# Three product-key memory heads held in SBUF and five gathered, with the stair of counts made in the token layout by 16-bit integers

**Trace summary.** How to read it: one execution, slowest core, us unless ns; L and a number is a source line. 1 busy time by engine, 2 the same in 40 slices (tenths; PEclk the granted TensorE clock), 3 DMA queues, 4 the chain that set the end, 5 groups by cost and what they waited for, 6 DMA issues and landing times.

```text
span 16184.1 us, 279816 instructions
## 1 busy us (share of the span) xinstructions
PE 10829.1 (67%) x67106; PEld 8344.5 (52%) x67874; DVE 11807.8 (73%) x53533; ACT 9044.6 (56%) x25210; POOL 12208.5 (75%) x12420
## 2 busy tenths in 40 slices
PE   4666666766666666766666666666766666666666
PEld 3455555555455555555555555555555455455554
DVE  6777777777777777777777777777777777777775
ACT  3555555555555555555555555555555555555554
POOL 5777777777777777777777777777777777777776
PEclk8777777777777777777777777777777777777776
DMA  2222222222222222222222222222222222222222
GB/s 54 52 52 52 53 53 52 52 53 53 53 52 53 53 53 52 52 53 53 53 52 53 53 53 52 53 52 53 52 53 53 53 52 53 53 53 52 52 53 45
DMA packets 422131, 848.60 MB, mean 52 GB/s; under 512 B 217152, under 2 KB 219328, under 8 KB 420032
## 3 DMA queue, kind: packets, MB, share of 16 engines
q0 software_dynamic: 399360, 816.06, 23.1%
q1 hardware_dynamic: 20928, 11.72, 0.3%
HBM read 822.79 MB, written 4.19 MB: 51 GB/s over the span
## 4 chain that ended last, share of the span: by engine, by line
POOL 75%; issue 24%; DVE 0%; PE 0%; POOLq 0%; ACT 0%; DMA 0%; DVEq 0%; ACTq 0%; SPq 0%
POOL kv L511 74%; POOL feat L495 1%; DVEq L1067 0%; POOLq L509 0%; DMA params_sb<-params 0%; DVE newton L1084 0%; POOLq L409 0%; POOLq L520 0%; DVE rstd L1086 0%; DVE picked L1286 0%; ACT kv L722 0%; DMA feat<-feature_table,feat_idx 0%; POOLq L503 0%; PE bank L832 0%; PE bank L872 0%
## 5 line engine op out<-in xcount | busy, mean ns | idle before, releaser
L511 POOL DMA_INDIRECT kv<-memory_table,rows x12288 | 12087.1, 984 | 3804.6 <-issue 3744.3
L722 ACT ACTIVATE kv<-kv,weight 128x128 f32<-128x128 f32 x12288 | 3836.2, 396 | 906.5 <-DMA kv<-memory_table,rows 906.5
L1036 PE MATMUL bank<-table,wgt 128*128 128x128 f32 x16384 | 2356.1, 291 | 0.1
L1036 PEld LDWEIGHTS bank<-table,wgt 128*128 128x128 f32 x16384 | 2180.3, 206 | 39.5
L977 PE MATMUL bank<-idx_b,sel_rank 16*128 16x512 bf16 x1024 | 576.4, 563 | 2414.5 <-DVE hot L1341 2263.4
L702 ACT ACTIVATE wgt<-bank 128x512 f32<-128x512 f32 x2048 | 1222.6, 597 | 1324.3 <-PE bank L1005 877.3
L531 ACT ACTIVATE cnt_rep<-bank 128x256 f32<-128x256 f32 x1024 | 392.4, 383 | 2806.2 <-PE bank L978 2806.1
L689 ACT ACTIVATE short<-bank,short_col 128x512 bf16<-128x512 f32 x2048 | 1404.4, 686 | 269.7 <-PE bank L993 269.7
L977 PEld LDWEIGHTS bank<-idx_b,sel_rank 16*128 16x128 bf16 x1024 | 100.2, 98 | 2707.8 <-issue 2692.6
L1001 PE MATMUL bank<-s_hi,sel 128*128 128x256 bf16 x4096 | 1183.0, 289 | 45.1 <-ACT wgt L702 44.8
L1001 PE MATMUL bank<-s_lo,sel 128*128 128x256 bf16 x4096 | 1186.6, 290 | 0.0
(11 more groups left out here) (290 smaller groups left out, 23767.6 us busy)
## 6 DMA issues: line engine op xcount, KB each, us to landing
kv<-memory_table,rows POOLq DMA_INDIRECT x12288
out<-h SPq DMA_DIRECT2D x128, 32.0 KB
feat<-feature_table,feat_idx POOLq DMA_INDIRECT x128, 3.3
params_sb<-params SPq DMA_DIRECT2D x1, 1901.0 KB, 9.7
kv<-params SPq DMA_DIRECT2D x1, 1280.0 KB, 5.6
tok_i<-tokens SPq DMA_DIRECT2D x1, 64.0 KB, 9.4
table<-memory_table SPq DMA_DIRECT2D x1, 0.5 KB, 23.2
```

The source lines that it names most:

```text
L511: pool.indirect_dma_start(kv[:, h, t, :], None, memory_table, bass.IndirectOffsetOnAxis(rows[k][:, h, t:t + 1], 0)).then_inc(kv_landed[h], 16)
L722: ins = nc.scalar.activation(kv[:, h, t, :], kv[:, h, t, :], ACT.Copy, scale=weight[k][:, h, t:t + 1])
L1036: ins = mm(ps_acc[:, h * T:(h + 1) * T], wgt[u % 2][:, j, h, :], table[:, h, c, :], start=(c == 0 and h == 0), stop=(c == CHUNKS - 1), ski ...
```

**Old kernel.**

| | before |
|---|---|
| median of 3 runs | 16184.06 us |
| profiled execution, its own time and span | 16184.1 us |
| GpSimd (POOL) busy | 12208.5 us (75%) |
| VectorE (DVE) busy | 11807.8 us (73%) |
| TensorE (PE) busy | 10829.1 us (67%) |
| ScalarE (ACT) busy | 9044.6 us (56%) |
| chain that ended last | POOL 75%, issue 24% |
| DVE waits that end on PE lines 796, 823, 827, 1051 | 500.3, 477.3, 395.3, 361.8 us |
| granted PE clock, 8020 to 8060 us | 0.50 |
| granted PE clock, 8080 to 8110 us | 1.00 |

**Computes.**

```python
sim = jnp.einsum('pbnhd,pkhd->pbnhk', q, pk_keys)
scores, idx = jax.lax.top_k(sim, 16)                    # both sides
index = idx[0][..., :, None] + idx[1][..., None, :] * 64 # 16 x 16 pairs
score = scores[0][..., :, None] + scores[1][..., None, :]
final_scores, pk_idx = jax.lax.top_k(score, 16)
kv_scores = jax.nn.softmax(final_scores, axis=-1)
k = jnp.einsum('bnhk,bnhkd->bnhd', kv_scores, keys_table[ind])
v = jnp.einsum('bnhk,bnhkd->bnhd', kv_scores, values_table[ind])
# causal attention over the tokens with q, k, v, then "@ Wo"
```

**Modification.**

`DENSE` goes from 2 to 3, so `GATHERED` from 6 to 5. A unit is now one chunk with its three heads (384 columns), 32 units in place of 16 of 512 columns. Only head 2 is summed by TensorE; VectorE still sums four heads. The eight steps over ranks, with their one-hot tiles, are gone; VectorE builds the stair per token with 16-bit integers and a tree of minima, and TensorE turns it over once. The ticks of the weave are set anew.

```diff
-DENSE = 2
+DENSE = 3
-BY_TENSOR = (2, 3)
+BY_TENSOR = (2,)
-UNIT = 512 // (DENSE * T)
-UNITS = CHUNKS // UNIT
+SLOTS = DENSE
+UNITS = CHUNKS * DENSE // SLOTS
-MIXER_PACE = 2.4
+MIXER_PACE = 1.95
-HEAD_TICKS = 17.42
+HEAD_TICKS = 18.0
-AFTER_PACE = 1.88
+AFTER_PACE = 1.52
-UNIT_TICK = 35
-PER_UNIT = 3
+UNIT_TICK = 11
+PER_UNIT = 2.29
...
 # select, VectorE, at its end
+                V.scalar_tensor_tensor(marks[:, 0, :, :], top_f[:, GATHERED:HEADS, :], float(KEY_STEP), partners_n[:, :, :],
+                                       ALU.mult, ALU.add)
+                V.scalar_tensor_tensor(marks[:, 1, :, :], top_f[:, HEADS + GATHERED:GROUPS, :], float(KEY_STEP),
+                                       par("ranks_left").rearrange("p (h r) -> p h r", h=DENSE), ALU.mult, ALU.add)
+                done()
+                shape = [T, DENSE, KEYS, TOP]
+                for side in range(2):
+                    V.tensor_tensor(gaps, marks[:, side, :, :].unsqueeze(2).to_broadcast(shape),
+                                    key_steps[:, :, :].unsqueeze(1).to_broadcast(shape), ALU.subtract)
+                    done()
+                    V.tensor_tensor(best8.bitcast(U16), gaps[:, :, :, 0:8].bitcast(U16), gaps[:, :, :, 8:16].bitcast(U16), ALU.min)
+                    done()
+                    yield 101 + 3 * side
+                    V.tensor_tensor(best4[side], best8[:, :, :, 0:4].bitcast(U16), best8[:, :, :, 4:8].bitcast(U16), ALU.min)
+                done()
+                both4 = low16[:, 0:2 * quarter].rearrange("p (s i r) -> p s i r", s=2 * DENSE, i=KEYS)
+                V.tensor_tensor(best2, both4[:, :, :, 0:2], both4[:, :, :, 2:4], ALU.min)
+                done()
+                V.tensor_tensor(best1, best2[:, :, :, 0], best2[:, :, :, 1], ALU.min)
+                done()
+                by_side = best1.rearrange("p (s h) i -> p s h i", s=2)
+                for side in range(2):
+                    ins = V.scalar_tensor_tensor(stair_tok[:, :, side, :], by_side[:, side, :, :], float(KEY_STEP),
+                                                 by_side[:, side, :, :], ALU.is_lt, ALU.mult)
                 ins.then_inc(dense_in_ready, 1)
...
 # dense, VectorE
-                for c in range(RANK_PAIRS):
...
-                    V.scalar_tensor_tensor(hot[c % 2][:, 0, :], ps_s[:, 0:DT], par("iota_key"), cnt_rep[c % 2][:, :],
-                                           ALU.is_equal, ALU.mult)
-                    V.tensor_scalar(hot[c % 2][:, 1, :], ps_s[:, DT:2 * DT], par("iota_key"),
-                                    par("rank_weight")[:, c:c + 1], ALU.is_equal, ALU.mult).then_inc(hot_ready, 1)
...
 # dense, TensorE
+                for h in range(DENSE):
+                    mm(ps_s[:, h * T:(h + 1) * T], stair_tok[:, h, :, :].rearrange("p s k -> p (s k)"), ident_b[:, :],
+                       start=True, stop=True)
...
-                        mm(ps_s[:, 0:2 * DT], pick, idx_b[:, :], start=True, stop=True)
-                        mm(ps_d[:, 0:DT], pick, cnt_b[:, :], start=True, stop=True).then_inc(rank_ready, 1)
...
-                    for j in range(UNIT):
-                        c = u * UNIT + j
-                        for h in range(DENSE):
-                            ins = mm(ps_acc[:, h * T:(h + 1) * T], wgt[u % 2][:, j, h, :], table[:, h, c, :],
-                                     start=(c == 0 and h == 0), stop=(c == CHUNKS - 1), skip_group_check=True)
+                    for j in range(SLOTS):
+                        c, h = divmod(u * SLOTS + j, DENSE)
+                        ins = mm(ps_acc[:, h * T:(h + 1) * T], wgt[u % 2][:, j, :], table[:, h, c, :],
+                                 start=(c == 0 and h == 0), stop=(c == CHUNKS - 1), skip_group_check=True)
```

More of the change, by code:

```diff
@@ L24 @@
 U32 = mybir.dt.uint32
+I16 = mybir.dt.int16
+U16 = mybir.dt.uint16
 BF16 = mybir.dt.bfloat16
@@ L34 @@
 GROUPS = 2 * HEADS
-DENSE = 2
+DENSE = 3
 GATHERED = HEADS - DENSE
 CHUNKS = KEYS * KEYS // 128
-BY_TENSOR = (2, 3)
+BY_TENSOR = (2,)
 BY_VECTOR = [h for h in range(GATHERED) if h not in BY_TENSOR]
-UNIT = 512 // (DENSE * T)
-UNITS = CHUNKS // UNIT
-RANK_PAIRS = TOP // 2
-MIXER_PACE = 2.4
-MIXER_START = 0.61
-AFTER_START = -0.22
-SELECT_PACE = 0.9
-SELECT_START = 0
[L49 to L52, removed]
-HEAD_TICKS = 17.42
+SLOTS = DENSE
+UNITS = CHUNKS * DENSE // SLOTS
+MIXER_PACE = 1.95
+MIXER_START = 0.5
+AFTER_START = -0.2
+SELECT_PACE = 0.73
+SELECT_START = 0
+SCALE_TICK = 11.6
+HEAD_TICKS = 18.0
 SCALE_PACE = 0.8
-SUM_AFTER = 16.13
+SUM_AFTER = 13.1
 SUM_PACE = 1.04
-DENSE_END = 90.07
-AFTER_PACE = 1.88
-RANK_TICKS = 2.64
-UNIT_TICK = 35
-PER_UNIT = 3
-AFTER_WEIGHTS = 3
-ROWS_AFTER = 1.0
+DENSE_END = 88.0
+AFTER_PACE = 1.52
+UNIT_TICK = 11
+PER_UNIT = 2.29
+AFTER_WEIGHTS = 2.3
+ROWS_AFTER = 0.8
 DKEY = D // 2
-PICK_HEADS = GATHERED // 2
+PICK_HEADS = (GATHERED + 1) // 2
 CAND = [TOP // (i + 1) for i in range(TOP)]
@@ L78, with strips @@
 LOG1P_TERMS = 8
+KEY_STEP = 32
+def strips(u):
+    at, out = u * SLOTS, []
+    while at < (u + 1) * SLOTS:
+        c, h = divmod(at, DENSE)
+        heads = min(DENSE - h, (u + 1) * SLOTS - at)
+        out.append((c, h, heads, (at - u * SLOTS) * T))
+        at += heads
+    return out
 def param_layout():
@@ L84, in param_layout @@
         ("ident", T, T), ("causal", T, T), ("cand_base", NCAND, T), ("head_offset", GATHERED * TOP, T),
-        ("iota_expert", EXPERTS, T), ("ones_row", T, 1), ("iota_key", 1, 128), ("rank_weight", RANK_PAIRS, 128),
+        ("iota_expert", EXPERTS, T), ("ones_row", T, 1), ("iota_key", KEYS, T), ("ranks_left", DENSE * TOP, T),
         ("w_ig", 128, 128), ("b_ig", 1, 128), ("w_visit", D, VISIT), ("b_visit", 1, D),
@@ L204, in build_program @@
         einv = [sb(f"einv{k}", [T, HEADS]) for k in range(2)]
-        idx_raw = sb("idx_raw", [T, 2, DENSE, TOP])
         weight = [sb(f"weight{k}", [T, GATHERED, TOP]) for k in range(2)]
@@ L211, in build_program @@
         sel = sb("sel", [128, KEYS, KEYS], BF16)
-        sel_rank = sb("sel_rank", [TOP, TOP, KEYS], BF16)
-        to_key = sb("to_key", [128, 2, 128], BF16)
+        ident_b = sb("ident_b", [128, 128], BF16)
+        key_steps = sb("key_steps", [T, KEYS, TOP], I16)
+        marks = sb("marks", [T, 2, DENSE, TOP], I16)
         cand3 = sb("cand3", [T, DENSE, NCAND])
@@ L217, in build_program @@
         sd = sb("sd", [T, DENSE, 128])
-        idx_b = sb("idx_b", [TOP, 2 * DT], BF16)
-        cnt_b = sb("cnt_b", [TOP, DT], BF16)
+        stair_tok = sb("stair_tok", [T, DENSE, 2, KEYS], BF16)
         s_hi = sb("s_hi", [128, DT], BF16)
@@ L223, in build_program @@
         s_r1 = sb("s_r1", [128, DT])
-        s_r2 = sb("s_r2", [128, DT])
-        cnt_rep = [sb(f"cnt_rep{k}", [128, DT]) for k in range(2)]
-        hot = [sb(f"hot{k}", [128, 2, DT], BF16) for k in range(2)]
         stair = sb("stair", [128, DT], BF16)
-        short = sb("short", [128, UNIT * DT], BF16)
+        short = sb("short", [128, SLOTS * T], BF16)
         push_down = sb("push_down", [128, 128], BF16)
         short_col = sb("short_col", [128, 1])
-        wgt = [sb(f"wgt{k}", [128, UNIT, DENSE, T]) for k in range(2)]
+        wgt = [sb(f"wgt{k}", [128, SLOTS, T]) for k in range(2)]
+        half = DENSE * KEYS * TOP
+        spare16 = picked[:, :, :, :].rearrange("p h k c -> p (h k c)").bitcast(I16)
+        gaps = spare16[:, 0:half].rearrange("p (h i r) -> p h i r", h=DENSE, i=KEYS)
+        best8 = spare16[:, half:half + half // 2].rearrange("p (h i r) -> p h i r", h=DENSE, i=KEYS)
+        low16 = scores2[:, :, :].rearrange("p g k -> p (g k)").bitcast(U16)
+        quarter = half // 4
+        best4 = [low16[:, s * quarter:(s + 1) * quarter].rearrange("p (h i r) -> p h i r", h=DENSE, i=KEYS) for s in range(2)]
+        best2 = spare16[:, 0:quarter].bitcast(U16).rearrange("p (s h i r) -> p (s h) i r", s=2, h=DENSE, i=KEYS)
+        best1 = spare16[:, quarter:quarter + quarter // 2].bitcast(U16).rearrange("p (s h i) -> p (s h) i", s=2, h=DENSE)
         kk = sb("kk", [T, HEADS, D])
@@ L337, in build_program @@
         selectors_ready = sem("selectors_ready")
+        scores_used = sem("scores_used")
         dense_in_ready = sem("dense_in_ready")
@@ L341, in build_program @@
         split_ready = sem("split_ready")
[L342 to L346, removed]
         unit_ready = sem("unit_ready")
@@ L585, in select @@
                     act.wait_ge(params_landed, 16)
-                    act.wait_ge(dense_in_ready, count)
+                    act.wait_ge(scores_used, count)
                 for s in range(2):
@@ L673, in dense @@
                 act.wait_ge(denseT_ready, n)
-                copy(idx_b[:, :], ps_s[0:TOP, 0:2 * DT])
-                copy(cnt_b[:, :], ps_d[0:TOP, 0:DT])
-                copy(s_hi[:, :], ps_d[:, 256:256 + DT]).then_inc(denseT_taken, 1)
-                for c in range(RANK_PAIRS):
[L678 to L686, removed]
+                copy(s_hi[:, :], ps_d[:, 0:DT])
```

(84 more changed lines are left out.)

**Effect.** New time over old: 1.0119, so slower.

The kernel after takes 16375.54 us (median of 4 runs, 16365.87 to 16384.18), the kernel before 16183.55 us in the same comparison: a ratio of 1.0119, 95% interval 1.0106 to 1.0132. It is 1.2% slower, though a sixth of the gathers has gone.

A forecast was written before the change was run, and what follows sets the result against it. GpSimd was taken to bound the kernel: 108 to 113 us a round after, with waits 111; 128 rounds make 14208 us, plus 133 us of start and end about 14340, shaded to 14250 us, range 13800 to 14900.

The forecast's parts named there:

- the fixed order leaves little slack for waits, so I add 2 to 3 us: Waits between engines after the change: 2 to 3 us added to GpSimd's 108 to 113, taken as 111 us a round.
- What bounds the kernel before: GpSimd in the kernel before: gathers busy 12087.1 us plus 3804.6 us between them, 15892 us of the 16184.
- Holds of GpSimd: Gathers held back by two-input VectorE operations: the tree adds about 9 us a round, 3.5 if 16-bit is twice as fast.
- The lengths listed for the 9 us: Tree's two-input operations: two of 3072 elements, two of 1536, three of about 768, at 3.3, 1.7 and 0.9 us.
- VectorE's work: VectorE after the change: 92 us busy, some 11 of drains, loses 8 and 2, gains 9 to 15: 102 to 109.
- The 8 us that the rank steps took before: VectorE work removed by the change: the eight rank steps, 8 us a round.
- TensorE's work: TensorE after the change: half as many table matmuls (9 us) and score columns more, rank steps and 16 sums less: near 99 us.
- The strongest way to end slower: Dense units outlast 2.3 us at TensorE's 0.50 clock, VectorE and TensorE wait mutually: above 126 us a round, 16300 us.
- All ways to end slower together: Whole kernel after the change slower than before: chance 0.04.
- the faster case: 16-bit data twice as fast on VectorE, holds about 3.5 us a round; for it about 14340 was shaded to 14250 us.

**Why the forecast was wrong.**

The forecast was 14250 us (13800 to 14900), faster; measured were 16375.54 us, 1.2% slower than before.

**The main cause of the measured outcome** is the fixed order in which the engines take their work. In the kernel after, the waits from VectorE to TensorE to ScalarE and back close to a ring of 127 us a round (one of the 128 sequences), while the two fullest engines need far less: GpSimd 105 us with its issue (10287.1 + 3147 us over 128), VectorE 93 us and about 11 of drains. With the same instructions and only the tick constants of the weave changed, the kernel took 14253.91 us, 0.8786 of before (0.8769 to 0.8804). The gathers had stopped to matter: with half of them left out the kernel after took 16364.8 us. The largest single wait that the order made on TensorE, for the mixer's `xn`, was 396.2 us before, 1100.9 us after and 304.5 us with the other constants.

**What failed is one step**, that "the fixed order leaves little slack for waits, so I add 2 to 3 us" to what the busiest engine needs, which gave 111 us a round. The busiest engine needs 105 us, and the order added 22: 127 us a round. The profile of before had a sign of it. VectorE was idle 4376 us, 34 us a round, some 20 us of it in waits for TensorE and ScalarE, and the forecast allowed 2 to 3 us for waits. They didn't shrink when GpSimd got less to do: VectorE is idle 4447 us after, some 21 us a round of it in such waits. Nor did they hang on GpSimd before: with half the gathers left out of the kernel before, 48 a round, it took 15997.39 us, 0.9857 (0.9831 to 0.9884) of before. The kernel before stood 1.4% above a ring of its own, and that was about all that a relief of GpSimd could bring without another order.

**What bounds the kernel before: right, but only half of it.** GpSimd was the limit (75% of the chain, 24% issue); it was one of two limits that lay some 1.8 us a round apart (1.4% of 16184 us over 128), and the chain that ended last shows only the longer.

**Holds of GpSimd: right in kind, too large in size.** That VectorE operations with two SBUF inputs hold gathers back was forecast to cost 9 us a round more, or 3.5 us if 16-bit data go twice as fast. (The lengths listed for the 9 us add up to 12.7 us, and 3072 elements at 1.1 ns are 3.4 us, not 3.3.) 16-bit data do go about twice as fast: the subtraction of 3072 elements took 1.75 us where the row search in float32 takes 2.66 us for 2400. The two subtractions held one gather each in the stretch shown, by 1.1 and 0.9 us; a gather beside a minimum of 0.60 us was not held. With the 16-bit stair alone, and six heads still gathered, the gathers took 12216.5 us in sum for 12087.1, 1.0 us a round more, and the kernel took 16324.7 us, 1.0064 of before (1.0047 to 1.0081): that is the price of the holds. So GpSimd needed 105 us a round and not 108 to 113. The Trainium skill, page "VectorE: DVE Perf Modes", section "What auto-detection actually checks", says that the engine takes its double rate if every tensor is 16-bit with step 1 or -1. The trace agrees on both sides: a minimum of 768 results took 558 ns, and the next, of 384 results with inputs of step 2, took 558 ns too. On the holds, the page "SBUF — State Buffer" of the Trainium skill, section "Who interferes with whom", says that an operation of VectorE with two SBUF inputs contends with a GpSimd instruction that reads SBUF; the two gathers that took 2.06 and 1.83 us for 0.94 agree.

**VectorE's work: right.** Forecast were 102 to 109 us a round with drains; it is 93.1 us busy (11922.9/128) and about 11 us of drains. (The 8 us that the rank steps took before are 492.9 us of one operation, the only one that the rows cited show, and 546.1 us of the other, over 128.) But it was not on the path as a full engine: with the subtraction and the tree left out, 922 us of VectorE less, the kernel after took 16499.93 us, no less than with them.

**TensorE's work: too high.** Forecast near 99 us a round, measured 11653.8/128 = 91 us, at a mean clock of 0.81 for the 0.74 of before.

**The strongest way to end slower** was that units of the dense heads outlast their 2.3 us at the 0.50 clock until VectorE and TensorE wait for each other. It had the mutual waiting right. Its time, 16300 us, came near by luck, as its origin is not what the runs show: TensorE stood 9.73 us in one piece with the weights of the next table matmuls ready, because a transpose for the mixer came first in its order, and its mean clock was higher than before, not lower. With the new tick constants its busy time fell by 525 us only, so slow matmuls are, by this estimate, at most about 4 of the 22 us that the order added. All ways to end slower together were given a chance of 0.04.

**The closeness of 14254 us to the forecast is in part luck.** That time belongs to another order than the one forecast for. In it GpSimd needs 106 us a round, (10459.2 + 3124 us)/128, and 4 us are added, 110 in all, where the forecast had some 108 and 3, 111 in all, and then went down from 14340 to 14250 us for the faster case. The engine's work was put 2 us too high and the waits 1 us too low, and they offset each other.

**What another order alone could have brought before** was not measured. GpSimd's busy time and issue there are 12208.5 + 3782 = 15991 us of the 16184, with six gathered heads, so it is an estimate from the profile that the kernel before had no more than about 1% to win. The gain needs the change and the order together.

**What to carry to other kernels.**

Where several engines run fixed, interleaved programs, the limit can be the longest ring of waits and not the busiest engine; before work is moved off an engine, ask what the time would be if that engine were free. Leaving out half of its work in one run answers that: here it would have said 1.4%. And when a change moves work between engines, the order must be set anew against measured durations, or its gain can stay unseen: the same instructions took 16375.54 us in one order and 14253.91 us in another.

**What the hardware showed that was not expected.**

Eight VectorE operations, 8.1 us a round, left out made one kernel 0.6% slower (1.0178 of before for 1.0119) and another 1.2% faster (0.8681 for 0.8786): what an operation is worth depends on the order it stands in. Leaving them out also let the two operations behind them come a little earlier in the order, and no run parts the two. The granted clock of TensorE differed between the orders too, with the same matmuls: 0.814 over the span of the kernel after, 0.892 with the new constants.
